# Second attention's projections: layer norms in closed form, split products, landmark means of the tokens

## The chip, the cores and the metric

The kernel runs on one core of a Trainium2 chip. The metric is the device time of one execution in microseconds. It computes with TensorE (PE, matrix products into PSUM), VectorE (DVE), ScalarE (ACT) and GpSimd (POOL); SyncE (SP) issues most transfers.

## The reference

Three layers on 2 x 48 x 48 tokens of 256 numbers, each added to its input: a neighbourhood attention, a Nystrom attention with 8 heads and 128 landmarks, and a mixture of experts. The part that matters is the second layer's beginning. Tokens are normalised twice (once by the caller, once in the layer), then projected.

```python
def _ln_t(v, eps=1e-05):
    m = jnp.mean(v, axis=-1, keepdims=True)
    s = jnp.var(v, axis=-1, keepdims=True)
    return (v - m) / jnp.sqrt(s + eps)

def _L1_attn_ref(x, gamma, beta, w_qkv, ...):      # called with _ln_t(t); t = t + the result
    mu = x.mean(-1, keepdims=True)
    var = ((x - mu) ** 2).mean(-1, keepdims=True)
    xn = (x - mu) * jax.lax.rsqrt(var + 1e-05) * gamma + beta
    q, k, v = jnp.split(xn @ w_qkv.T, 3, axis=-1)
    ...
    q_l = q.reshape(b, HEADS, M, l, DH).mean(3)    # l = 18 tokens to a landmark
    k_l = k.reshape(b, HEADS, M, l, DH).mean(3)
    ...
    return x + out                                 # out = ... @ w_out.T + b_out
```

## The kernel before

The program is a row of stages with a barrier between them: no engine enters a stage before all have left the one ahead. Within a stage each engine has its own list of instructions, run in order, with semaphores between engines. The stages are loading, the first attention's projections (`neighbourhood_qkv`), the neighbourhood attention, the second attention's projections (`nystrom_qkv`, L764), landmarks and inverse (`landmarks_and_pinv`), landmark values, output, gates, experts.

`nystrom_qkv` goes through 12 groups of 384 tokens (3 tiles of 128), six to a picture; the first two groups of a picture are written out, the others run in a hardware loop of two. SyncE loads a group into `t_in` (L804), two deep. DVE takes mean and variance (L833, L836), adds epsilon (L838), waits for GpSimd's power of -1/2 (L876) and normalises into `a_tok` (L841), then does all of it once more from `a_tok` into `xn`. GpSimd adds `t_in` and `a_tok` (L881) and the output bias (L883) into `resid`. TensorE transposes `xn` (L906) into banks 0 and 1; ScalarE evicts with gamma and beta (L958); TensorE then makes Q and K (L914, four outputs of 384 columns in banks 2 to 5) and V (L920, three tiles of 256 columns in banks 6 and 7) in fp32, which the trace records as two passes to a product. ScalarE evicts Q and K (L947) and V (L950). DVE sums Q and K over six tokens (L819), two groups behind. TensorE's order is: transposes of group g, products of group g-1. At the end DVE sums the sums (L861) and scales them (L865) into the landmark means `q_l`, `k_l`.

Ahead of the groups TensorE transposes the weights (L892, L896) and ScalarE copies them (L938, L939).

The first attention's projections are already made as split products (`split_product`, L116, its three products on L119 to L121): each operand is the sum of a float32r upper and lower part, and hi x hi, hi x lo and lo x hi are added in PSUM.

Of the kernel before, what the change touches and what calls it, by code (L numbers as in the profile page):

```python
# [13 lines left out]
F32 = mybir.dt.float32  # L14
# [749 lines left out]
def nystrom_qkv(k):  # L764
# [3 lines left out]
    with ctx:  # L768
        wqkv = sb("wqkv", [P, CH, 3 * D])

        q_sums = k.kl_z[:, :, 1:, :].rearrange("p n h m -> p n (h m)")
        k_sums = k.z_t[:, :, 1:, :].rearrange("p n h m -> p n (h m)")
        t_in = sb("t_in", [P, 2, GT, D])
        a_tok = sb("a_tok", [P, 2, GT, D])
        xn = sb("xn", [P, 2, GT, D])
        xn_t = sb("xn_t", [P, 2, CH, GRP])
        stats = sb("stats", [P, GT, 6])
        mv = sb("mv", [P, 2, GT, 2])
        ve = sb("ve", [P, 2, GT])
        rstd = sb("rstd", [P, 2, GT])  # L780
        t_landed = [sem("t_landed0"), sem("t_landed1")]
        w_transposed, w_copied = sem("w_transposed"), sem("w_copied")
        dve_step, var_ready, rstd_ready = sem("dve_step"), sem("var_ready"), sem("rstd_ready")
        a_ready, xn_ready, resid_step = sem("a_ready"), sem("xn_ready"), sem("resid_step")
        tr_done, xn_copied, summed = sem("tr_done"), sem("xn_copied"), sem("summed")
        qk_mm, qk_out, v_mm, v_out = sem("qk_mm"), sem("qk_out"), sem("v_mm"), sem("v_out")
        t_view = k.x1.rearrange("(g t p) d -> g p t d", t=GT, p=P)
        NW = 3 * D // P

        def pairs(eng):  # L790
            for b in range(B):
                for i in turns(eng, GB // 2, 1):
                    yield b, i

        with stage_block(k, "qkv1") as block:
            @block.sync
            def _(sp):
                for b, i in pairs(sp):
                    for s in range(2):
                        g = b * GB + 2 * i + s  # L800

                        wait_apart(sp, k.spare, (xn_ready, g - 1))
                        wait_apart(sp, k.spare, (resid_step, 2 * (g - 1)))
                        sp.dma_start(t_in[:, s, :, :], t_view[g]).then_inc(t_landed[s], 16)  # L804

            @block.vector
            def _(dve):
                STEPS = 4

                def link(ins, base, n):  # L810
                    ins.then_inc(dve_step, 1)
                    wait_apart(dve, k.spare, (dve_step, base + n))

                def sum_steps(g, b, gb):
# [10 lines left out]
                for b, i in pairs(dve):  # L825
                    for s in range(2):
# [3 lines left out]
                        def norm(src, dst, r, n0):  # L830

                            for t in range(GT):
                                last = nc.vector.bn_stats(stats[:, t, :], src[:, t, :])  # L833
# [1412 lines left out]
```

## Time and profile before

| | us |
|---|---|
| median of 3 runs | 1613.42 (1612.14 to 1617.14) |
| profiled execution, its time | 1614.05 |
| profiled execution, its span | 1612.1 |
| busy in the span: TensorE | 1420.3 (88%) |
| VectorE | 1054.0 (65%) |
| ScalarE | 721.3 (45%) |
| GpSimd | 414.6 (26%) |

The span goes from the first to the last instruction of the profiled execution; the run's own time is 1.95 us more. A busy share is a mean over all stages. A row of a timeline gives start, length, engine, line, operation and what it writes and reads, and in brackets how long the engine sat idle before and what released it. Several instructions of a line in a row are merged (x3). A matmul's length runs beyond the start of the next one: what one costs is the distance between starts.

### The profile page before, as it was taken

What the parts mean: (1) busy time and instruction counts of PE and PEld (TensorE: products, weight loads), DVE (VectorE), ACT (ScalarE), POOL (GpSimd) and SP (SyncE); (2) the same over time, 40 slices, a digit from 0 to 9 for tenths busy, and PEclk for the clock granted to TensorE, in tenths of its full rate; (3) what the DMA queues carried; (4) which work ended last, traced back from release to release, by engine and by line L of the source; (5) the groups of instructions that cost most, each with busy time, mean ns of one, the idle gap of its engine ahead of it and who ended that gap; (6) DMA issues with size and microseconds to landing.
All of it is one profiled execution on the core that took longest, in us unless ns stands there. A gap on an engine that the chain in (4) does not pass through costs nothing. (4 is left out here: it accounts for less than half of the span.)

```text
span 1612.1 us, 31903 instructions
## 1 busy us (share of the span) xinstructions
PE 1420.3 (88%) x10096; PEld 1221.8 (76%) x10096; DVE 1054.0 (65%) x2342; ACT 721.3 (45%) x1923; POOL 414.6 (26%) x558
## 2 busy tenths in 40 slices
PE   3992999999387767999999989999759999999998
PEld 3982776766255437996776779998359999999998
DVE  4553999999678855445663148888346656666664
ACT  3552777777133323444554146666023333334332
POOL 1002222222344416302110035554112213213110
PEclk7995999999689977999999989999879999999999
DMA  6788687775110004604640000000030100010000
GB/s 198 255 317 264 219 266 254 254 256 173 40 40 29 20 23 159 159 0 108 121 93 1 1 4 1 1 1 1 1 106 1 52 11 21 20 62 0 1 30 30
DMA packets 100541, 144.76 MB, mean 90 GB/s; under 512 B 15194, under 2 KB 86170, under 8 KB 98914
## 3 DMA queue, kind: packets, MB, share of 16 engines
q1 hardware_dynamic: 88546, 105.64, 20.0%
q0 software_dynamic: 11904, 37.97, 8.9%
q8 instruction: 49, 0.80, 0.2%
q14 instruction: 42, 0.34, 0.1%
HBM read 97.71 MB, written 44.48 MB: 88 GB/s over the span
## 5 line engine op out<-in xcount | busy, mean ns | idle before, releaser
L2045 ACT ACTIVATE moe_hid<-banks,moe_b 128x384 f32<-128x384 f32 x192 | 111.7, 582 | 268.5 <-PE banks L121 268.5
L749 ACT ACTIVATE na_probs<-banks,na_neg_max 96x252 f32<-96x252 f32 x384 | 175.7, 460 | 85.1 <-DVE na_neg_max L686 70.6
L2086 DVE CAST moe_hid_hi<-moe_hid 128x384 fp32r<-128x384 f32 x192 | 106.7, 556 | 150.3 <-ACT moe_hid L2045 148.8
L686 DVE TENSOR_REDUCE na_neg_max<-banks 96x2 f32<-96x504 f32 x192 | 128.3, 669 | 24.0 <-PE banks L598 24.0
L119 PE MATMUL banks<-moe_y_hi,moe_w_hi 128*128 128x384 f32 x384 | 132.1, 344 | 12.5 <-DVE moe_w_lo L2110 12.4
L2088 DVE TENSOR_TENSOR moe_hid_lo<-moe_hid,moe_hid_hi 128x384 fp32r<-128x384 f32 x192 | 129.4, 674 | 6.7
L119 PE MATMUL banks<-moe_hid_hi,moe_w_hi 128*128 128x384 f32 x384 | 130.3, 339 | 0.0
L120 PE MATMUL banks<-moe_y_lo,moe_w_hi 128*128 128x384 f32 x384 | 129.9, 338 | 0.0
L121 PE MATMUL banks<-moe_y_hi,moe_w_lo 128*128 128x384 f32 x384 | 129.9, 338 | 0.0
L121 PE MATMUL banks<-moe_hid_hi,moe_w_lo 128*128 128x384 f32 x384 | 129.2, 336 | 0.0
L120 PE MATMUL banks<-moe_hid_lo,moe_w_hi 128*128 128x384 f32 x384 | 129.1, 336 | 0.0
L598 PE MATMUL banks<-na_k_w,na_q_w 128*96 128x252 f32 x384 | 93.1, 328 | 33.4 <-DMA na_q_w<-hot_rows 32.5
L694 DVE COPY na_probs_t<-banks 126x384 f32<-126x384 f32 x192 | 103.0, 536 | 6.0 <-PE banks L609 5.8
L609 PE MATMUL banks<-ident,na_probs 96*126 96x96 f32 x768 | 104.2, 258 | 0.5 <-ACT na_probs L749 0.5
L609 PEld LDWEIGHTS banks<-ident,na_probs 96*126 96x126 f32 x768 | 77.5, 143 | 22.4 <-ACT na_probs L749 1.0
L119 PEld LDWEIGHTS banks<-moe_y_hi,moe_w_hi 128*128 128x128 f32 x384 | 72.8, 190 | 13.0 <-issue 12.5
L1728 ACT ACTIVATE z_t<-banks,out_neg_max 128x128 f32<-128x128 f32 x288 | 78.3, 390 | 7.4 <-DVE out_neg_max L1674 7.4
L1323 PE MATMUL banks<-lmv_probs_t,lmv_v_w 128*32 128x128 f32 x576 | 81.4, 278 | 0.0
L598 PEld LDWEIGHTS banks<-na_k_w,na_q_w 128*96 128x96 f32 x384 | 49.3, 169 | 34.1 <-DMA na_k_w<-na_bad 32.6
L914 PE MATMUL banks<-qkv_xn_t,qkv_wqkv 128*128 128x384 f32 x192 | 73.9, 545 | 0.0
L119 PEld LDWEIGHTS banks<-moe_hid_hi,moe_w_hi 128*128 128x128 f32 x384 | 72.2, 188 | 2.2 <-DVE moe_hid_lo L2088 1.6
L749 ACT ACTIVATION_READ_ACCUMULATOR na_probs<-banks,na_neg_max 96x1 f32 x384 | 73.4, 191 | 0.0
(275 smaller groups left out, 3427.9 us busy)
## 6 DMA issues: line engine op xcount, KB each, us to landing
na_k_w<-k_parts SPq DMA_DIRECT2D x24, 672.0 KB, 7.7
k_w<-k_parts POOLq DMA_DIRECT2D x48, 288.0 KB, 7.7
na_v_w<-v_pad SPq DMA_DIRECT2D x96, 126.0 KB
q_parts<-qkv_qk SPq DMA_DIRECT2D x24, 384.0 KB, 3.2
k_parts<-qkv_qk SPq DMA_DIRECT2D x24, 384.0 KB, 3.7
na_q_w<-q_parts SPq DMA_DIRECT2D x24, 384.0 KB, 6.9
moe_raw_w<-in_w SPq DMA_DIRECT2D x8, 1024.0 KB
na_k_w<-k_parts POOLq DMA_DIRECT2D x12, 672.0 KB, 6.1
```

The costliest lines, as they stand in the source:

```text
L119: nc.tensor.matmul(out, left[0], right[0], start=first, stop=False)
L120: nc.tensor.matmul(out, left[0], right[1], start=False, stop=False)
L121: return nc.tensor.matmul(out, left[1], right[0], start=False, stop=last)
L598: last = nc.tensor.matmul(banks[0:QT, S_BANK + p, e * KEYS:(e + 1) * KEYS].rearrange("p (r c) -> p r c", c=WC), q_w[:, s, h, c * QT:(c + 1 ...
L609: last = nc.tensor.transpose(banks[0:KC, T_BANK + p % 2, (NCK * e + ck) * QT:(NCK * e + ck + 1) * QT], probs[:, p % 2, e, ck * KC:(ck + 1) ...
L686: nc.vector.tensor_reduce(neg_max[:, c, 2 * p:2 * p + 2], banks[0:QT, S_BANK + p, 0:2 * KEYS].rearrange("p (e m) -> p e m", e=2), axis=AX. ...
L694: nc.vector.tensor_copy(probs_t[:, p // 2, p % 2, :], banks[0:KC, T_BANK + p % 2, 0:2 * NCK * QT]).then_inc(copied, 1)
L749: nc.scalar.activation(probs[:, p % 2, e, :], banks[0:QT, S_BANK + p, e * KEYS:(e + 1) * KEYS], ACT.Exp, bias=neg_max[:, c, h:h + 1], accu ...
L1323: last = nc.tensor.matmul(banks[0:DH, O_BANK + h % 2, 0:LM], v_w[:, h % 2, c * GT + t, :], probs_t[:, c % 2, t * P:(t + 1) * P], start=(c ...
L2045: nc.scalar.activation(hid[:, m % RAW, :], banks[:, H_BANK + m % 2, 0:GRP], ACT.Gelu, bias=b1[:, n, m:m + 1]).then_inc(h_act, 1)
L2086: nc.vector.tensor_copy(hid_hi[:, m % RING, :], hid[:, m % RAW, :]).then_inc(hid_hi_ready, 1)
L2088: nc.vector.tensor_tensor(hid_lo[:, m % RING, :], hid[:, m % RAW, :], hid_hi[:, m % RING, :].bitcast(F32), ALU.subtract).then_inc(hid_read ...
```

## The change

Only `nystrom_qkv` changes. All loops are written out.

- The two norms are one: with mean m and variance v of a token, the scale of the first is (v + eps)^-1/2 and that of both together (v(1 + eps) + eps^2)^-1/2. DVE takes the statistics once and makes two epsilon columns a tile; GpSimd raises the six columns of a group to -1/2 in one instruction; DVE makes from them `gain` and `shift`; ScalarE normalises from `t_in` (`normalised`).
- The residual sum is made by DVE from `t_in`, `gain`, `shift` and the bias, in two passes of three instructions; GpSimd has only the powers.
- gamma is multiplied into the weights once, beta's products become biases of Q, K and V, made once by TensorE. ScalarE adds the Q and K biases as it evicts, DVE adds V's.
- Weights and transposed tokens are split into float32r parts; the projections are split products.
- Landmark means are taken of the tokens: DVE sums the transposed tokens in PSUM over six, at the end over three, and TensorE multiplies the 256 sums with the Q and K weights, in fp32, at the end of the stage.

```diff
@@ -766,122 +766,157 @@
-wqkv = sb("wqkv", [P, CH, 3 * D])
+w_hi, w_lo = sb("w_hi", [P, CH, 3 * D], F32R), sb("w_lo", [P, CH, 3 * D], F32R)
+early = k.k1[:, CH:, :].rearrange("p n s -> p (n s)")
+w_raw = early[:, 0:CH * 3 * D].rearrange("p (j n) -> p j n", j=CH)
+w_scaled = early[:, CH * 3 * D:2 * CH * 3 * D].rearrange("p (j n) -> p j n", j=CH)
+beta_rows = k.xT[:, 1, SEQ:SEQ + CH * P].rearrange("p (j n) -> p j n", j=CH)
...
+xn = sb("xn", [P, GT, D])
+xt_hi, xt_lo = sb("xt_hi", [P, 2, CH, GRP], F32R), sb("xt_lo", [P, 2, CH, GRP], F32R)
+b_qk = sb("b_qk", [P, 2 * CH])
+b_v = sb("b_v", [P, D])
...
+        for g in range(NG):
+            wait(sp, xn_made, g - 1)
+            wait(sp, resid_made, g - 1)
+            sp.dma_start(t_in[:, g % 2, :, :], t_view[g]).then_inc(t_landed[g % 2], 16)
...
+        def statistics(g):
+            s = g % 2
+            dve.wait_ge(t_landed[s], 16 * (g // 2 + 1))
+            for t in range(GT):
+                last = nc.vector.bn_stats(stats[:, t, :], t_in[:, s, t, :])
+            link(last)
+            for t in range(GT):
+                last = nc.vector.bn_aggr(mv[:, s, t, :], stats[:, t, :])
+            link(last)
+            nc.vector.tensor_scalar(ve[:, s, 0, :], mv[:, s, :, 1], 1e-5, None, ALU.add)
+            nc.vector.tensor_scalar(ve[:, s, 1, :], mv[:, s, :, 1], 1.0 + 1e-5, 1e-10, ALU.mult, ALU.add).then_inc(var_ready, 1)
+        def coefficients(g):
+            s = g % 2
+            dve.wait_ge(rstd_ready, g + 1)
+            wait(dve, xn_made, g - 1)
+            nc.vector.tensor_scalar(gain[:, s, :], rstd[:, s, 0, :], 1.0, None, ALU.add)
+            nc.vector.scalar_tensor_tensor(shift[:, s, :, :], mv[:, s, :, 0].unsqueeze(1).to_broadcast([P, 2, GT]), -1.0,
+                                           rstd[:, s, :, :], ALU.mult, ALU.mult).then_inc(coef_ready, 1)
+        def residual(g):
+            s = g % 2
+            dve.wait_ge(coef_ready, g + 1)
+            for t in range(GT):
+                last = nc.vector.scalar_tensor_tensor(k.resid[:, g * GT + t, :], t_in[:, s, t, :], gain[:, s, t:t + 1],
+                                                      k.b_out1[:, :], ALU.mult, ALU.add)
+            last.then_inc(resid_half, 1)
+            dve.wait_ge(resid_half, g + 1)
+            for t in range(GT):
+                last = nc.vector.tensor_scalar(k.resid[:, g * GT + t, :], k.resid[:, g * GT + t, :], shift[:, s, 0, t:t + 1], None, ALU.add)
+            last.then_inc(resid_made, 1)
+        def lower(g):
+            s, b = g % 2, g // GB
+            dve.wait_ge(hi_ready, g + 1)
+            wait(dve, v_mm, 2 * (g - 1))
+            nc.vector.tensor_tensor(xt_lo[:, s, :, :], banks[:, 0:CH, 0:GRP], xt_hi[:, s, :, :].bitcast(F32), ALU.subtract).then_inc(lo_ready, 1)
             n = GRP // LSTEP
-            for of, to in ((k.q1, q_sums), (k.k1, k_sums)):
-                last = nc.vector.reduce_sum(to[:, b * CH:(b + 1) * CH, bass.ds(gb * n, n)],
-                                            of[:, b * CH:(b + 1) * CH, bass.ds(gb * GRP, GRP)].rearrange("p j (m l) -> p j m l", l=LSTEP),
-                                            axis=AX.X)
-            last.then_inc(summed, 1)
+            nc.vector.reduce_sum(x_sums[:, :, b, (g - b * GB) * n:(g - b * GB + 1) * n],
+                                 banks[:, 0:CH, 0:GRP].rearrange("p j (m l) -> p j m l", l=LSTEP), axis=AX.X).then_inc(summed, 1)
+        def values_out(g):
+            b, t0 = g // GB, g % GB * GT
+            if g == 0:
+                dve.wait_ge(b_v_ready, 1)
+            for i, n in enumerate((2, 1)):
+                dve.wait_ge(v_mm, 2 * g + i + 1)
+                nc.vector.tensor_tensor(k.v1[:, b * CH:(b + 1) * CH, t0 + 2 * i:t0 + 2 * i + n, :].rearrange("p j t e -> p t j e"),
+                                        banks[:, V_BANK + i, 0:n * D].rearrange("p (t j e) -> p t j e", t=n, j=CH),
+                                        b_v[:, :].rearrange("p (j e) -> p j e", j=CH).unsqueeze(1).to_broadcast([P, n, CH, P]),
+                                        ALU.add).then_inc(v_out, 1)
...
-                norm(t_in[:, s, :, :], a_tok[:, s, :, :], 0, 0).then_inc(a_ready, 1)
...
-                norm(a_tok[:, s, :, :], xn[:, s, :, :], 1, 2).then_inc(xn_ready, 1)
...
+        for j in range(CH):
+            last = nc.vector.tensor_copy(beta_rows[:, j, :], k.shift1[:, j:j + 1].to_broadcast([P, P]))
+        last.then_inc(beta_spread, 1)
+        statistics(0)
+        dve.wait_ge(w_copied, 1)
+        for j in range(CH):
+            last = nc.vector.tensor_scalar(w_scaled[:, j, :], w_raw[:, j, :], k.scale1[:, j:j + 1], None, ALU.mult)
+        last.then_inc(w_made, 1)
+        coefficients(0)
+        statistics(1)
+        dve.wait_ge(w_hi_ready, 1)
+        nc.vector.tensor_tensor(w_lo[:, :, :], w_scaled[:, :, :], w_hi[:, :, :].bitcast(F32), ALU.subtract).then_inc(w_ready, 1)
+        dve.wait_ge(bias_done, 1)
+        nc.vector.tensor_scalar(b_qk[:, 0:CH], banks[:, 5, 0:CH], QK_SCALE, None, ALU.mult)
+        nc.vector.tensor_copy(b_qk[:, CH:2 * CH], banks[:, 5, CH:2 * CH]).then_inc(bias_ready, 1)
+        nc.vector.tensor_copy(b_v[:, :], banks[:, 5, 2 * CH:2 * CH + D]).then_inc(b_v_ready, 1)
+        residual(0)
+        coefficients(1)
+        for g in range(NG):
+            lower(g)
+            if g + 1 < NG:
+                residual(g + 1)
+            if g + 2 < NG:
+                statistics(g + 2)
+            if g:
+                values_out(g - 1)
+            if g + 2 < NG:
+                coefficients(g + 2)
+        dve.wait_ge(xn_made, NG)
+        for j in range(CH):
+            last = nc.vector.tensor_tensor(w_again[:, j, :], w_hi[:, j, 0:2 * D].bitcast(F32), w_lo[:, j, 0:2 * D].bitcast(F32), ALU.add)
+        last.then_inc(w_again_ready, 1)
         dve.wait_ge(summed, NG)
-        for to, of in ((k.k_l, k_sums), (k.q_l, q_sums)):
-            for n in range(NGR):
-                last = nc.vector.reduce_sum(to[:, n, :], of[:, n, :].rearrange("p (m l) -> p m l", l=LT // LSTEP), axis=AX.X)
-        last.then_inc(summed, 1)
-        dve.wait_ge(summed, NG + 1)
-        for l in (k.k_l, k.q_l):
-            nc.vector.tensor_scalar(l[:, :, :], l[:, :, :], 1.0 / LT, None, ALU.mult)
+        nc.vector.reduce_sum(pooled, x_sums.rearrange("p j b (m l) -> p j b m l", l=LT // LSTEP), axis=AX.X).then_inc(pooled_ready, 1)
+        values_out(NG - 1)
...
-                def power(r):
-                    pool.wait_ge(var_ready, 2 * g + r + 1)
-                    nc.gpsimd.tensor_tensor(rstd[:, r, :], ve[:, r, :], k.neg_half[:, 0:GT], ALU.pow).then_inc(rstd_ready, 1)
-                power(0)
-                power(1)
-                res = k.resid[:, bass.ds(g * GT, GT), :]
-                nc.gpsimd.tensor_tensor(res, t_in[:, s, :, :], a_tok[:, s, :, :], ALU.add).then_inc(resid_step, 1)
-                wait_apart(pool, k.spare, (resid_step, 2 * g + 1))
-                nc.gpsimd.tensor_tensor(res, res, k.b_out1[:, :].unsqueeze(1).to_broadcast([P, GT, D]),
-                                        ALU.add).then_inc(resid_step, 1)
+            pool.wait_ge(var_ready, g + 1)
+            nc.gpsimd.tensor_tensor(rstd[:, s, :, :].rearrange("p r t -> p (r t)"), ve[:, s, :, :].rearrange("p r t -> p (r t)"),
+                                    k.neg_half[:, 0:1].to_broadcast([P, 2 * GT]), ALU.pow).then_inc(rstd_ready, 1)
...
+        for m in range(2 * CH):
+            for j in range(CH):
+                nc.tensor.matmul(banks[:, 5, m:m + 1], w_raw[:, j, m * P:(m + 1) * P], k.shift1[:, j:j + 1],
+                                 start=(j == 0), stop=(j == CH - 1))
+        pe.wait_ge(beta_spread, 1)
+        for j in range(CH):
+            last = nc.tensor.matmul(banks[:, 5, 2 * CH:2 * CH + D], beta_rows[:, j, :], w_raw[:, j, 2 * D:3 * D],
+                                    start=(j == 0), stop=(j == CH - 1))
+        last.then_inc(bias_done, 1)
...
-                    last = nc.tensor.matmul(banks[:, CH + m, 0:GRP], wqkv[:, j, m * P:(m + 1) * P],
-                                            xn_t[:, s, j, :], start=(j == 0), stop=(j == CH - 1))
+                    col = slice(None), j, slice(m * P, (m + 1) * P)
+                    last = split_product(nc, banks[:, CH + m, 0:GRP], (w_hi[col], w_lo[col]),
+                                         (xt_hi[:, s, j, :], xt_lo[:, s, j, :]), j == 0, j == CH - 1)
...
+                    last = split_product(nc, banks[:, V_BANK + t // 2, t % 2 * D:(t % 2 + 1) * D], (xt_hi[row], xt_lo[row]),
+                                         (w_hi[:, j, 2 * D:], w_lo[:, j, 2 * D:]), j == 0, j == CH - 1)
+                if t:
+                    last.then_inc(v_mm, 1)
+        for g in range(NG):
+            transpose(g)
+            if g:
+                project(g - 1)
+        project(NG - 1)
+        pe.wait_ge(w_again_ready, 1)
+        pe.wait_ge(pooled_ready, 1)
+        for m in range(2 * CH):
+            pe.wait_ge(qk_out, 2 * CH * (NG - 1) + m + 1)
+            for j in range(CH):
+                last = nc.tensor.matmul(banks[:, CH + m, 0:B * LM], w_again[:, j, m * P:(m + 1) * P],
+                                        pooled[:, j, :, :], start=(j == 0), stop=(j == CH - 1))
+            last.then_inc(lm_mm, 1)
...
+        def normalised(g):
+            s = g % 2
+            act.wait_ge(coef_ready, g + 1)
+            for t in range(GT):
+                last = nc.scalar.activation(xn[:, t, :], t_in[:, s, t, :], ACT.Identity, bias=shift[:, s, 1, t:t + 1],
+                                            scale=rstd[:, s, 1, t:t + 1])
+            last.then_inc(xn_made, 1)
+        def upper(g):
+            act.wait_ge(tr_done, g + 1)
+            wait(act, v_mm, 2 * (g - 1))
+            nc.scalar.copy(xt_hi[:, g % 2, :, :], banks[:, 0:CH, 0:GRP]).then_inc(hi_ready, 1)
+        def copies(g):
+            b, gb = g // GB, g % GB
+            for m in range(2 * CH):
+                act.wait_ge(qk_mm, 2 * CH * g + m + 1)
+                dst = (k.q1 if m < CH else k.k1)[:, b * CH + m % CH, gb * GRP:(gb + 1) * GRP]
+                nc.scalar.activation(dst, banks[:, CH + m, 0:GRP], ACT.Identity, bias=b_qk[:, m:m + 1],
+                                     scale=QK_SCALE if m < CH else 1.0).then_inc(qk_out, 1)
...
+        act.wait_ge(w_made, 1)
+        nc.scalar.copy(w_hi[:, :, :], w_scaled[:, :, :]).then_inc(w_hi_ready, 1)
+        normalised(0)
+        act.wait_ge(bias_ready, 1)
+        for g in range(NG):
+            upper(g)
+            if g + 1 < NG:
+                normalised(g + 1)
+            if g:
+                copies(g - 1)
+        copies(NG - 1)
+        for m in range(2 * CH):
+            act.wait_ge(lm_mm, m + 1)
+            to = k.q_l if m < CH else k.k_l
+            for b in range(B):
+                nc.scalar.activation(to[:, b * CH + m % CH, :], banks[:, CH + m, b * LM:(b + 1) * LM], ACT.Identity,
+                                     bias=b_qk[:, m:m + 1], scale=(QK_SCALE if m < CH else 1.0) / LT)
```

## Rows read from the trace of the kernel before

**Rows 1.** Busy time by stretch: us, busy us by engine, clock, DMA share, GB/s.

```profile
60.00:120.00 60.00, 57.07 (x381) 56.87 (x379) 32.30 (x59) 33.48 (x73) 0.00 (x0) 0.99 0.87 313
417.90:584.50 166.60, 119.37 (x424) 80.35 (x424) 123.09 (x274) 53.84 (x113) 64.53 (x48) 0.85 0.09 29
```

**Rows 2.** Timeline at the stage's end: start, length, engine, line, what.

```profile
584.04 0.42 DVE L865 TENSOR_SCALAR q_l<-q_l 128x512 f32<-128x512 f32 x1
585.15 0.26 POOL L1049 MEMSET pinv_ones<- 1x128 f32 x1 [21.65 <-POOLq L795]
```

**Rows 3.** Timeline of the stage's first group.

```profile
421.27 1.08 DVE L833 BATCH_NORM_STATS2 qkv_stats<-qkv_t_in 128x6 f32<-128x256 f32 x3 [8.65 <-DMA qkv_t_in<-x]
422.39 0.31 DVE L836 BATCH_NORM_AGGREGATE qkv_mv<-qkv_stats 128x2 f32<-128x6 f32 x3
422.73 0.17 DVE L838 TENSOR_SCALAR qkv_ve<-qkv_mv 128x3 f32<-128x3 f32 x1
423.06 0.89 POOL L876 TENSOR_TENSOR qkv_rstd<-qkv_ve,neg_half 128x3 f32<-128x3 f32 x1 [9.56 <-DVE qkv_ve L838]
423.09 0.63 ACT L939 COPY wout<-banks 128x512 f32<-128x512 f32 x1
423.98 1.06 DVE L841 TENSOR_SCALAR qkv_a_tok<-qkv_t_in,qkv_mv,qkv_rstd 128x256 f32<-128x256 f32 x3 [1.08 <-POOL qkv_rstd L876]
427.60 1.80 POOL L881 TENSOR_TENSOR resid<-qkv_t_in,qkv_a_tok 128x768 f32<-128x768 f32 x1
427.67 4.08 DVE L841 TENSOR_SCALAR qkv_xn<-qkv_a_tok,qkv_mv,qkv_rstd 128x256 f32<-128x256 f32 x3 [0.97 <-POOL qkv_rstd L876]
```

**Rows 4.** Timeline of TensorE, two groups in the middle.

```profile
477.64 0.88 PE L906 MATMUL banks<-ident,qkv_xn 128*128 128x128 f32 x6 [1.09 <-DVE qkv_xn L841]
478.36 5.33 PE L914 MATMUL banks<-qkv_xn_t,qkv_wqkv 128*128 128x384 f32 x16
483.52 2.75 PE L920 MATMUL banks<-qkv_wqkv,qkv_xn_t 128*128 128x256 f32 x12
490.03 0.87 PE L906 MATMUL banks<-ident,qkv_xn 128*128 128x128 f32 x6 [3.76 <-DVE qkv_xn L841]
490.74 7.02 PE L914 MATMUL banks<-qkv_xn_t,qkv_wqkv 128*128 128x384 f32 x16
```

**Rows 5.** DVE's instructions by line and form: busy us, mean ns.

```profile
L819 DVE TENSOR_REDUCE kl_z<-xT_q_yt x8 | 7.5, 940 | 0.0
L1098 DVE TENSOR_TENSOR pinv_a<-banks,pinv_mx 128x512 f32<-128x512 f32 x4 | 2.8, 691 | 0.1
L1127 DVE SCALAR_TENSOR_TENSOR pinv_poly<-banks,pinv_eyes 128x512 f32<-128x512 f32 x48 | 33.2, 692 | 25.6 <-PE banks L1172 25.6
L1127 DVE SCALAR_TENSOR_TENSOR pinv_poly<-pinv_z,pinv_eyes 128x512 f32<-128x512 f32 x24 | 18.9, 798 | 28.5 <-ACT pinv_z L1144 28.4
```

**Rows 6.** Timeline in the first attention's projections.

```profile
80.27 0.34 PE L120 MATMUL banks<-qkv_xn_lo,qkv_w_hi 128*128 128x384 f32 x1
80.45 0.33 PE L121 MATMUL banks<-qkv_xn_hi,qkv_w_lo 128*128 128x384 f32 x1
80.51 0.96 DVE L362 TENSOR_TENSOR qkv_xn_lo<-qkv_xn,qkv_xn_hi 128x768 fp32r<-128x768 f32 x1 [1.53 <-ACT qkv_xn_hi L418]
83.94 0.28 PE L119 MATMUL banks<-qkv_w_hi,qkv_xn_hi 128*128 128x256 f32 x1
84.06 0.28 PE L120 MATMUL banks<-qkv_w_lo,qkv_xn_hi 128*128 128x256 f32 x1
```

**Rows 7.** GpSimd's powers, by line and form.

```profile
L1582 POOL TENSOR_TENSOR out_rstd<-out_ve,neg_half 128x1 f32<-128x1 f32 x36 | 19.8, 549 | 30.1 <-DVE out_ve L1670 30.1
L224 POOL TENSOR_TENSOR gn_scale<-load_square,load_neg_half 128x4 f32<-128x4 f32 x1 | 1.0, 1025 | 29.9 <-DVE load_square L256 29.9
```

**Rows 8.** ScalarE's instructions, by line and form.

```profile
L418 ACT CAST qkv_xn_hi<-qkv_xn 128x768 fp32r<-128x768 f32 x12 | 10.0, 834 | 4.6 <-DVE qkv_xn L356 4.4
L2045 ACT ACTIVATE moe_hid<-banks,moe_b 128x384 f32<-128x384 f32 x192 | 111.7, 582 | 268.5 <-PE banks L121 268.5
```

More of the change, by code:

```diff
@@ L787, in nystrom_qkv @@
         t_view = k.x1.rearrange("(g t p) d -> g p t d", t=GT, p=P)
         NW = 3 * D // P
[L790 to L793, printed above, removed]
+        V_BANK = 6
         with stage_block(k, "qkv1") as block:
@@ L855, in _ @@
[L855 to L865 removed]
+                steps = 0
@@ L916, in project @@
                         last.then_inc(qk_mm, 1)
                     for t in range(GT):
-                        wait(pe, v_out, GT * g + t - 1)
+                        if t != 1:
+                            wait(pe, v_out, 2 * (g - 1) + t // 2 + 1)
                         for j in range(CH):
-                            last = nc.tensor.matmul(banks[:, 6 + (GT * s + t) % 2, 0:D], xn_t[:, s, j, t * P:(t + 1) * P],
-                                                    wqkv[:, j, 2 * D:3 * D], start=(j == 0), stop=(j == CH - 1))
@@ L922, in project @@
-                        last.then_inc(v_mm, 1)
-                for b, i in pairs(pe):
-                    for s in range(2):
-                        g = b * GB + 2 * i + s
-                        transpose(g, s)
-                        if not (isinstance(g, int) and g == 0):
-                            project(g - 1, 1 - s)
-                project(NG - 1, 1)
+                            row = slice(None), s, j, slice(t * P, (t + 1) * P)
+                            last = split_product(nc, banks[:, V_BANK + t // 2, t % 2 * D:(t % 2 + 1) * D], (xt_hi[row], xt_lo[row]),
+                                                 (w_hi[:, j, 2 * D:], w_lo[:, j, 2 * D:]), j == 0, j == CH - 1)
@@ L953, in _ @@
-                for b, i in pairs(act):
-                    for s in range(2):
-                        g = b * GB + 2 * i + s
-                        act.wait_ge(tr_done, g + 1)
-                        for j in range(CH):
-                            last = nc.scalar.activation(xn_t[:, s, j, :], banks[:, j, 0:GRP], ACT.Identity,
-                                                        bias=k.shift1[:, j:j + 1], scale=k.scale1[:, j:j + 1])
-                        last.then_inc(xn_copied, 1)
-                        if s == 1:
-                            copies(g - 1, b, 2 * i, 0)
-                        elif not (isinstance(i, int) and i == 0):
-                            copies(g - 1, b, 2 * i - 1, 1)
-                        elif b:
-                            copies(g - 1, b - 1, GB - 1, 1)
```

102 lines of the change are left out of this document (30 added, 72 removed).

## The prediction, made before the change was run

> **What bounds the kernel now.** I began with the page's slices, which show that no single engine is full around the second attention's projections, and then cut the stage out with the table of busy time by stretch: it lasts 166.6 us, from 417.9 to 584.5, and in it VectorE (DVE) is busy 123.1, TensorE (PE) 119.4, GpSimd (POOL) 64.5 and ScalarE (ACT) 53.8, with TensorE's clock at 0.85 [rows 1]. The timeline of the stage's end shows why this stretch can be priced alone: DVE's last instruction ends at 584.46, and GpSimd, idle for 21.65 us, starts the next stage at 585.15, released by the stage barrier [rows 2]. What is saved before the barrier is saved in the whole, unless the next stage slows; it is not part of the change.
>
> The timeline of the first group shows the inside. DVE works without a pause except for two waits on GpSimd's power: statistics 1.08, aggregate 0.31, epsilon 0.17, power 0.89, first norm 1.06, then the same again, and in the second round the norm takes 4.08 us for the same three instructions that took 1.06 in the first. Beside it GpSimd adds the residual (1.80 and again as long) [rows 3]. TensorE shows the group's pace: its transposes start at 477.64 and 490.03, 12.4 us apart, and the second waited 3.76 us for DVE's norm [rows 4]. Its own work, 0.88 + 5.33 + 2.75 = 8.96 us, fits in that. So DVE sets the pace, 12 groups at about 12.4 us.
>
> **The change, DVE first.** Per group it loses the second statistics, one power wait, all six norm instructions (1.06 + 4.08) and two reductions of 0.94 each [rows 3, 5]. It gets the following.
>
> - Lower part: one subtraction over 768 columns, 0.96 as in the first attention's split [rows 6], and one reduction over 768 columns, 0.94 [rows 5]. Both now read PSUM. Sum 1.90.
> - Residual: three scalar_tensor_tensor of 256 columns. The nearest row is 0.692 for 512 [rows 5]; from 0.692 at 512 to 0.96 at 768 is 1.05 ns a column, which gives 0.42. Three are 1.27. Then three tensor_scalar of 256, 0.353 each as the first norm (1.06 for three) [rows 3]. With one link between, 2.40.
> - Statistics, once: 1.08 + 0.31 + 0.17, a second epsilon instruction of 0.17, gaps of 0.04: 1.80.
> - Values out: one addition of 512 columns and one of 256 from PSUM, 0.69 [rows 5] and 0.42: 1.15 with the gap.
> - Power: it now has 6 columns. GpSimd took 549 ns for 1 column and 1025 for 4 [rows 7], 159 ns a column, so 1.34; the row of three (0.89) starts 0.16 after epsilon ends, and DVE goes on 0.03 after it [rows 3]: 1.53 from epsilon to coefficients. Values out covers 1.15 of it, 0.38 is left as a wait. If values out is late itself, the power is free.
> - Coefficients: two tiny instructions, 0.35.
>
> Sum 1.90 + 2.40 + 1.80 + 1.15 + 0.38 + 0.35 = 7.98; I take 8.0. Below, it is 7.4 if the power hides and the residual's tensor_scalar gains from having one scalar operand; above, 9.0 if links and PSUM reads each cost more.
>
> A rule speaks against the two PSUM reads. A subtraction of 512 columns from PSUM took 0.691 [rows 5], and 0.96 at 768 columns from SBUF gives 0.69 at 512 by the same slope [rows 6], so the row has no surcharge. The Trainium skill (VectorE: DVE Perf Modes, The TRN2 errata: SBUF-src ops) lists 120 fixed cycles for a PSUM source against 58 for SBUF, 65 ns more for each of two instructions here. By that page the sum would be 1.6 us longer over twelve groups; the measurement decides.
>
> **TensorE.** Split products in float32r start 0.17 apart for 384 columns and 0.12 apart for 256 in the first attention's projections [rows 6]. Per group 24 x 0.172 + 18 x 0.119 = 4.13 + 2.14 = 6.27, against 5.33 + 2.75 = 8.08 in fp32 (two passes each, 16 and 12) [rows 4]. With the transposes 7.14. So TensorE comes second, 0.9 us behind DVE. Its chain in a group also fits: transposes start when the lower part of the group before is done, the V products 5.1 us later, and they need the banks that values out frees 4.9 and 5.3 us after the same point; they may wait 0.2.
>
> **ScalarE.** Upper part 0.834 [rows 8]; three normalisations of 256 columns with pointer operands, at most the 0.582 of a 384-column one with a bias [rows 8], say 0.45: 1.35; four copies with bias at 0.582: 2.33. Sum 4.5 of 8.0. Normalising group g+1 waits for coefficients, which come last in DVE's turn, 1.9 before the next lower part ends; 1.35 + 0.1 fits, so the transposes are not late. Its queue then holds the copies of Q and K behind that wait, but TensorE needs the first of these banks only one group later. SyncE's load for group g+2 is issued when the residual of g is done, 7.6 us before its statistics; the first load landed 3.4 us after the stage began [rows 1, 3].
>
> **Prologue.** Loads land at 421.27, and the weights are copied at 423.72 (423.09 + 0.63) [rows 3]. Then in a chain: scaling the weights, two of 768 columns, 0.6 to 0.9 each, together 1.3 (425.1); upper weights on ScalarE, 1536 columns, between 0.83 and twice that [rows 8], 1.5 (426.7), covered by coefficients 0 and statistics 1 (427.3); lower weights 0.96 + 768 x 1.05 ns = 1.76 (429.1); bias copies 0.8, if TensorE has the 20 small bias passes done by then (0.23 a pass warm [rows 4], twice that cold: 428.3 to 433); residual 0 2.4; coefficients 1 0.35. The first lower part starts at about 432.7; for the bias passes I take 433.0, with 436 as the late end.
>
> **Epilogue.** From lower part 0 to lower part 10 are ten periods, 80 us: 513.0. There nothing is left for DVE to prepare, and TensorE sets the end: 1.9 for that lower part, 0.15, transposes 0.87, two projections 12.54, then the landmark products in fp32, 16 passes of 256 columns at 0.229 (2.75 / 12 [rows 4]) = 3.66, and the last two evictions, 0.8. That is 20.0, so the stage ends near 533. DVE's pooled sums (about 3.2 us after 523.4) are ready before TensorE's 528.5.
>
> **Sum.** 15.1 + 80 + 20 = 115.1 instead of 166.6: 51.5 us less. The profiled execution took 1614.05, its span 1612.1; the median of the three is 1613.42. From 1614.05 follows 1562.6, from the median 1562. I predict 1562.
>
> **Rivals.**
> (a) DVE hides the power, and TensorE paces at 7.14 plus 0.2 to 0.3 of handing over: 7.4 x 10, 6 us less: 1556. For it speaks that both engines are within 0.9 us of each other.
> (b) A longer period of 9 to 9.7, 1572 to 1579. Its mechanism is the port that DVE and GpSimd share. For it: the norm that took 1.06 alone and 4.08 beside GpSimd [rows 3]; scalar_tensor_tensor of 512 columns took 798 ns reading SBUF twice, but 692 reading PSUM [rows 5], both in a stage where GpSimd splits the keys. If the power blocks the additions of values out the whole 1.34, a period is 9.1. Against it: these additions read PSUM, and the residual's instructions, which read SBUF twice, run while GpSimd is idle. The Trainium skill (SBUF — State Buffer, SBUF: two separate sides) tells of that port as a lock held for an entire instruction, against a GpSimd operation and a DVE one in a two-port mode or with two SBUF inputs; by that page only the lower weights in the prologue could be held, once, up to 1.3 us. The same rival takes in stalls from the long unrolled streams; nothing in this stage shows one.
> (c) The other side: TensorE stays at the lower of its two levels (1.2 GHz) the whole stage. In the window its granted clock is 0.85 on average [rows 1], and after a pause of 3.76 us the projection that followed slowed [rows 4], while after 1.09 us it ran at full pace. At half pace a group costs 2 x 7.14 = 14.3; from the first transposes of group 1 at 435, twelve projections and eleven transposes take about 170, and the landmark products 7.3: the end is near 613, 29 us late: 1643. It decides from 12 us a group on. Against it: the pauses left are about 0.9 us a group, and in the first attention, where the same products fill TensorE (57.07 of 60 us), the granted clock is 0.99 [rows 1]. The Trainium skill (TensorE: Matmul & The Clock Gate, Part 1) says the lower level is the default and activity lifts it; by it the first one or two groups run slow, which DVE's pace covers.
> (d) No change: the stage's gain is handed back in a slower prologue or next stage. It would need 50 us, more than any idle stretch here.
>
> **How the numbers follow.** DVE at 7.7 to 8.5 (1558 to 1568) has 0.55, (a) 0.20, (b) 0.18, (c) 0.04, (d) 0.03. The range 1549 to 1579 takes in (a) with 7 us for a shorter prologue and (b) to its end. A measurement of this kernel can tell 0.3%, 5 us, from no change: faster 0.94, same 0.02, slower 0.04.
>
> **What would show it.** Right: DVE's lower parts 8.0 apart with one wait near 0.4 on GpSimd's power; no norm of 4 us; projections of 4.1 and 2.1 at full clock, TensorE waiting about 1 us before each transpose; the next stage's first instruction near 533.5. Wrong: TensorE waiting for ScalarE's normalisation, values out waiting for products, additions over 0.8 us beside the power, split products 0.34 apart, or a first lower part after 436.

## The result and the profile after

The changed kernel took 1545.21 us (median of 4 runs, 1543.81 to 1548.69), the kernel before 1612.78 beside it (4 runs, 1611.99 to 1617.14): a ratio of 0.957, 95% interval 0.954 to 0.9601. The forecast was 1562.0 with a range down to 1549, so the gain was larger than forecast and the time lay below the range. The profiled execution took 1546.11, its span was 1544.6.

Busy time by stretch, the changed kernel: the whole stage, then the prologue up to the first lower part, the next three turns of VectorE one by one, seven more together, and the epilogue. Columns as in [rows 1].

```profile
415.06:521.45 106.39, 100.05 (x628) 98.07 (x628) 84.92 (x251) 58.06 (x110) 17.58 (x12) 0.90 0.15 46
415.06:429.18 14.12, 10.41 (x42) 9.17 (x42) 9.17 (x34) 5.87 (x10) 4.36 (x2) 0.50 0.18 57
429.18:436.29 7.11, 5.15 (x18) 5.18 (x19) 5.57 (x21) 2.38 (x4) 1.32 (x1) 0.50 0.37 112
436.29:443.40 7.11, 7.11 (x48) 7.11 (x48) 6.49 (x22) 4.26 (x8) 1.32 (x1) 0.94 0.21 57
443.40:450.51 7.11, 7.11 (x50) 7.11 (x49) 6.50 (x22) 4.26 (x8) 1.32 (x1) 1.00 0.17 56
450.51:500.29 49.78, 49.78 (x343) 49.78 (x342) 45.47 (x143) 29.85 (x56) 9.25 (x7) 1.00 0.16 49
500.29:521.45 21.16, 20.49 (x134) 19.72 (x132) 11.72 (x21) 11.42 (x24) 0.00 (x0) 1.00 0.00 1
```

The stage lasts 106.4 us where it lasted 166.6 [rows 1]. In the third row, VectorE's first turn, TensorE still waited; in the three rows after it its busy time equals the stretch, and in the epilogue all but the last eviction. VectorE pauses some 0.6 us a turn, 0.51 of it for GpSimd's power. In the kernel before TensorE was busy 119 of 167 us. A full column does not yet show that TensorE sets the pace: a matmul's recorded length runs beyond the next start, so a pause of a tenth of a microsecond stays hidden. Which engine sets it is left to the experiments.

One turn of VectorE in the timeline answers to [rows 3]:

```profile
443.25 0.17 DVE L837 TENSOR_SCALAR qkv_gain<-qkv_rstd 128x3 f32<-128x3 f32 x1 [0.51 <-POOL qkv_rstd L918]
443.33 0.16 DVE L838 SCALAR_TENSOR_TENSOR qkv_shift<-qkv_mv,qkv_rstd 128x6 f32<-128x6 f32 x1
443.40 0.95 DVE L859 TENSOR_TENSOR qkv_xt_lo<-banks,qkv_xt_hi 128x768 fp32r<-128x768 f32 x1
444.27 0.95 DVE L861 TENSOR_REDUCE kl_z<-banks 128x128 f32<-128x768 f32 x1
445.13 1.27 DVE L846 SCALAR_TENSOR_TENSOR resid<-qkv_t_in,qkv_gain,w_lm 128x256 f32<-128x256 f32 x3
446.43 0.88 DVE L851 TENSOR_SCALAR resid<-resid,qkv_shift 128x256 f32<-128x256 f32 x3
447.23 1.07 DVE L824 BATCH_NORM_STATS2 qkv_stats<-qkv_t_in 128x6 f32<-128x256 f32 x3
448.34 0.31 DVE L827 BATCH_NORM_AGGREGATE qkv_mv<-qkv_stats 128x2 f32<-128x6 f32 x3
448.69 0.17 DVE L829 TENSOR_SCALAR qkv_ve<-qkv_mv 128x3 f32<-128x3 f32 x1
448.76 0.16 DVE L830 TENSOR_SCALAR qkv_ve<-qkv_mv 128x3 f32<-128x3 f32 x1
448.83 1.01 DVE L871 TENSOR_TENSOR v_y<-banks,qkv_b_v 128x512 f32<-128x512 f32 x2
450.36 0.17 DVE L837 TENSOR_SCALAR qkv_gain<-qkv_rstd 128x3 f32<-128x3 f32 x1 [0.51 <-POOL qkv_rstd L918]
450.51 0.95 DVE L859 TENSOR_TENSOR qkv_xt_lo<-banks,qkv_xt_hi 128x768 fp32r<-128x768 f32 x1
```

Read the starts, not the lengths: L859 at 443.40 is recorded for 0.95, but L861 starts 0.87 later. Rows start 0.08 to 0.10 before the end recorded for the one ahead, except where a semaphore links two (L846 to L851, L824 to L827, L827 to L829). The turn is 450.51 - 443.40 = 7.11.

TensorE's transposes in the timeline, which answer to [rows 4]:

```profile
431.14 1.51 PE L950 MATMUL banks<-ident,qkv_xn 128*128 128x128 f32 x6 [3.43 <-DVE kl_z L861]
440.97 0.82 PE L950 MATMUL banks<-ident,qkv_xn 128*128 128x128 f32 x6
447.94 0.82 PE L950 MATMUL banks<-ident,qkv_xn 128*128 128x128 f32 x6
454.93 0.82 PE L950 MATMUL banks<-ident,qkv_xn 128*128 128x128 f32 x6
```

The first interval is 9.83 us, at a granted clock of 0.50 and then 0.94; every later one is 6.97 to 6.99, and no row after the first shows a wait. So TensorE starts its continuous work at 431.14 and at once loses 2.8 us at the lower clock level (1.2 of 2.4 GHz). It then makes up 0.12 us a turn on VectorE, 1.2 us in ten turns, so it stays behind to the end and, by this reading, sets it.

The parts of the span, from the timelines of all profiled executions (the stage from SyncE's first load to the next stage's first VectorE instruction):

| us | ahead | stage | behind |
|---|---|---|---|
| before, four executions | 417.9, 411.9, 412.7, 415.4 | 166.9, 168.3, 166.7, 168.3 | 1027.3, 1027.0, 1029.4, 1027.3 |
| changed kernel, two | 415.1, 414.2 | 106.7, 105.3 | 1022.9, 1026.5 |
| power hidden | 411.1 | 105.5 | 1022.5 |
| TensorE warmed | 415.2 | 104.0 | 1022.8 |
| both of these | 414.1 | 102.8 | 1027.3 |
| fp32 products | 417.9 | 122.3 | 1027.7 |
| no residual additions on GpSimd | 416.7 | 133.3 | 1027.3 |
| stage held | 416.1 | 107.0 | 1027.9 |

Part of the stage's spread lies in the prologue. From the first load to the transposes of the second group, at 431.14 above, it is 16.1 us in the changed kernel's first execution and in the run with fp32 products, and 15.0 to 15.1 in the repeat and in every other variant. In the first execution the granted clock is 0.50 in the whole prologue; in the repeat it is 1.00 from 4 to 6 us behind the stage's start, and TensorE's small products for the biases, on which VectorE waited in the first execution, take 2.6 us from start to start instead of 3.4. So the variants are best compared with the repeat's 105.3.

### The profile page after: what moved, and what is told of

It reads as the page before. It is cut to its first block and busy times, and to the rows that moved or that the text cites. A ratio compares the mean times of both kernels' runs of the same rounds, so it can differ in the third digit from the quotient of the medians.

```text
span 1544.6 us, 31841 instructions
## 1 busy us (share of the span) xinstructions
PE 1392.2 (90%) x10300; PEld 1233.1 (80%) x10300; DVE 1015.6 (66%) x2319; ACT 726.4 (47%) x1920; POOL 368.9 (24%) x522
## 5 line engine op out<-in xcount | busy, mean ns | idle before, releaser
L120 PEld LDWEIGHTS banks<-moe_y_lo,moe_w_hi 128*128 128x128 f32 x384 | 73.0, 190 | 0.0
```

The source lines that it names most:

```text
L120: nc.tensor.matmul(out, left[0], right[1], start=False, stop=False)
```

## The experiments

Theory T: after the change TensorE sets the pace. Theory V, the forecast's: VectorE does, and its turn was only mis-sized.

**VectorE relieved.** The second half of the residual moves behind the statistics, where it covers the wait on GpSimd's power. SyncE's next load then waits for the first half alone, which is the last on VectorE to read the tokens.

```diff
-                    wait(sp, resid_made, g - 1)
+                    wait(sp, resid_half, g - 1)
...
                     last.then_inc(resid_half, 1)
+                def residual_shift(g):
...
                     dve.wait_ge(resid_half, g + 1)
...
                         statistics(g + 2)
+                    if g + 1 < NG:
+                        residual_shift(g + 1)
```

> The changed kernel, with DVE's wait for GpSimd's power (0.51 us a group) covered: the second half of the residual goes between the statistics and the values' eviction. Theory TensorE (since the changed kernel's 431 us it never pauses, 6.99 us a group, and sets the end): the stage stays at 106.4 within 0.4, DVE waits elsewhere. Theory VectorE (its 7.11 a group sets the pace, as predicted): the period falls to 6.6 and the stage to about 101.5.

Measured: 1547.43 against 1606.19 for the kernel before in that set of runs, ratio 0.9638 (0.9595 to 0.9681); the stage 105.5, within the changed kernel's own 105.3 to 106.7. It is 1.2 below the first execution, more than the 0.4 that T allowed; the prologue is 1.1 shorter, and against the repeat nothing is gained. The transposes stay 6.99 apart, and VectorE's freed half microsecond comes back as a wait for ScalarE's upper part, which waits for the transposes:

```profile
442.83 0.82 PE L957 MATMUL banks<-ident,qkv_xn 128*128 128x128 f32 x6
449.82 0.81 PE L957 MATMUL banks<-ident,qkv_xn 128*128 128x128 f32 x6
444.52 0.96 DVE L863 TENSOR_TENSOR qkv_xt_lo<-banks,qkv_xt_hi 128x768 fp32r<-128x768 f32 x1 [0.51 <-ACT qkv_xt_hi L1012]
451.51 0.96 DVE L863 TENSOR_TENSOR qkv_xt_lo<-banks,qkv_xt_hi 128x768 fp32r<-128x768 f32 x1 [0.53 <-ACT qkv_xt_hi L1012]
```

Theory V is out for the changed kernel: a VectorE that needs half a microsecond less a turn gains nothing.

**TensorE warmed.** 22 products of the identity with itself, written to a bank that is not yet used, fill TensorE's idle time ahead of the first projection.

```diff
+                idle_products(8)
                 pe.wait_ge(w_copied, 1)
...
                     if g:
                         project(g - 1)
+                    else:
+                        idle_products(14)
```

> The changed kernel with products of the identity with itself (results unused) where TensorE is idle in the prologue: 8 ahead of the wait for the weights, 14 behind the first transposes. The first projection took 8.7 us at a granted clock of 0.5 where later ones take 6.2. Theory TensorE: if the clock is up by then, the first projection takes 6.2 and the stage ends 1.7 us earlier (2.9 less TensorE's 0.12 a group until DVE is the later one), 104.7. Theory VectorE: stage unchanged, 106.4. If the clock does not rise earlier: 106.4 to 108 by both.

Measured: 1544.65 in the same set, ratio 0.9612 (0.9561 to 0.9662); the stage 104.0 (104.7 expected by T). The first interval falls from 9.83 to 7.10, at a granted clock of 1.00:

```profile
430.26 0.85 PE L956 MATMUL banks<-ident,qkv_xn 128*128 128x128 f32 x6 [0.95 <-DVE kl_z L861]
437.36 0.85 PE L956 MATMUL banks<-ident,qkv_xn 128*128 128x128 f32 x6
444.47 0.85 PE L956 MATMUL banks<-ident,qkv_xn 128*128 128x128 f32 x6
456.57 0.17 DVE L837 TENSOR_SCALAR qkv_gain<-qkv_rstd 128x3 f32<-128x3 f32 x1 [0.51 <-POOL qkv_rstd L918]
444.47:451.57 7.10, 7.10 (x49) 6.98 (x49) 6.49 (x21) 4.16 (x9) 1.32 (x1) 1.00 0.19 55
```

But the later intervals grow from 6.99 to 7.10, VectorE's turn, and VectorE again waits 0.51 on the power. With no late start TensorE is the faster of the two, by 0.12 us, and the pace changes hands. TensorE's busy column is as full here (7.10 of 7.10) as in the changed kernel, although it now waits for VectorE: the column alone would have named the wrong engine.

**Both together.**

> Both earlier edits together: identity products in TensorE's idle prologue, and the residual's second half moved between statistics and values out, where it covers GpSimd's power. Theory A (in the second run VectorE's own 7.10 us a group, with its wait on the power, had become the pace once TensorE's clock was up): VectorE's turn falls to about 6.6, TensorE's 6.99 sets the pace again, transposes 6.99 apart, ten of them 1.1 us shorter: the stage lasts about 102.8 instead of 103.9. Theory B (the 0.11 us a group came from handing over between the engines, not from the power): transposes stay 7.10 apart, the stage at 103.9. Theory C (VectorE alone sets the pace): 6.6 apart, about 98.9. In all three the median of times lies 2.5 to 8 us below the changed kernel's.

Measured: the stage 102.8, as theory A there expected. The transposes are 6.99 apart, the first interval 7.02, and VectorE, whose turn is now 458.92 - 452.54 = 6.38 (6.6 expected), catches up and then waits:

```profile
436.15 0.82 PE L963 MATMUL banks<-ident,qkv_xn 128*128 128x128 f32 x6
443.14 0.82 PE L963 MATMUL banks<-ident,qkv_xn 128*128 128x128 f32 x6
452.54 0.95 DVE L863 TENSOR_TENSOR qkv_xt_lo<-banks,qkv_xt_hi 128x768 fp32r<-128x768 f32 x1
458.92 0.95 DVE L863 TENSOR_TENSOR qkv_xt_lo<-banks,qkv_xt_hi 128x768 fp32r<-128x768 f32 x1
465.80 0.96 DVE L863 TENSOR_TENSOR qkv_xt_lo<-banks,qkv_xt_hi 128x768 fp32r<-128x768 f32 x1 [0.42 <-ACT qkv_xt_hi L1020]
```

In time this cannot be told from the changed kernel: 1546.57 against 1548.31 beside it, ratios 0.9582 (0.9556 to 0.9608) and 0.9583 (0.955 to 0.9616); the 2.5 us or more that were expected in the median did not come. The stage is 2.5 us shorter than the repeat's and 2.7 shorter than with the power hidden alone, 0.2% of the whole; in both cases the first interval is shorter by as much (9.44 and 9.76 there).

**The split products undone.** Q, K and V of the changed kernel as one fp32 product each of the upper parts; the lower parts are made but left out of the sums.

```diff
-                            last = split_product(nc, banks[:, CH + m, 0:GRP], (w_hi[col], w_lo[col]),
-                                                 (xt_hi[:, s, j, :], xt_lo[:, s, j, :]), j == 0, j == CH - 1)
+                        last = nc.tensor.matmul(banks[:, CH + m, 0:GRP], w_hi[col].bitcast(F32),
+                                                xt_hi[:, s, j, :].bitcast(F32), start=(j == 0), stop=(j == CH - 1))
...
```

> The changed kernel with the Q, K and V products in fp32 of the upper parts alone (the lower parts are left out of the products): two passes in place of three products. By the rows of before a group's products take 8.08 in place of 6.17. Theory TensorE: 12 x 1.9 = 23 us more, stage 129, transposes 8.9 apart. Theory VectorE: TensorE has at least 0.9 us of slack a group, so 10 to 12 us more, stage 117 to 118.

Measured: 1569.43 in a single execution, the stage 122.3, 15.6 us more than that of the changed kernel's first execution, which has the same prologue and the same first interval (9.84). TensorE's later intervals are 8.41, and VectorE waits for it:

```profile
452.22 0.82 PE L950 MATMUL banks<-ident,qkv_xn 128*128 128x128 f32 x6
452.88 5.33 PE L963 MATMUL banks<-qkv_xt_hi,qkv_w_hi 128*128 128x384 f32 x16
460.63 0.82 PE L950 MATMUL banks<-ident,qkv_xn 128*128 128x128 f32 x6
462.31 0.96 DVE L859 TENSOR_TENSOR qkv_xt_lo<-banks,qkv_xt_hi 128x768 fp32r<-128x768 f32 x1 [0.92 <-ACT qkv_xt_hi L1005]
```

Neither number expected was met. The direction is T's, the size is not: a group costs 8.41 - 6.99 = 1.42 more, eleven of them 15.6. I had priced fp32 by the recorded lengths 5.33 + 2.75 [rows 4]; from start to start the products take 8.41 - 0.66 = 7.75, not 8.08, and the split products 6.99 - 0.57 = 6.42, not 6.17.

**The port in the kernel before.** GpSimd's two additions are cut to 4 of 256 columns; a second load brings the tokens into the residual, so its other columns lack their sums. VectorE waits for both loads.

```diff
+                        sp.dma_start(k.resid[:, bass.ds(g * GT, GT), :], t_view[g]).then_inc(t_landed[s], 16)
...
-                        nc.gpsimd.tensor_tensor(res, t_in[:, s, :, :], a_tok[:, s, :, :], ALU.add)
+                        nc.gpsimd.tensor_tensor(res[:, :, 0:4], t_in[:, s, :, 0:4], a_tok[:, s, :, 0:4], ALU.add)
...
```

> The kernel before, with GpSimd's two residual additions cut to 4 of 256 columns; the tokens are brought into the residual by a second load instead, so the sums of the other columns are left out. Theory A (VectorE's second norm took 4.08 us instead of 1.06 because GpSimd's additions held the shared port): the norm takes 1.1, VectorE's turn falls from 12.4 by 3.0 to 9.4, just above TensorE's 8.96 of work, and the stage from 166.6 to about 131, so the program to about 1577. Theory B (the 4.08 comes from the norm's own operands or from the writes): the norm stays at 4.1, the turn at 12.4, the time at 1613. It prices how much of the change's gain was the port: under A some 36 of the stage's 60 us, the other 24 being instructions and passes that are gone.

Measured: 1579.2 in a single execution, the stage 133.3.

```profile
453.22 0.21 POOL L882 TENSOR_TENSOR resid<-qkv_t_in,qkv_a_tok 128x12 f32 x1
453.29 1.06 DVE L842 TENSOR_SCALAR qkv_xn<-qkv_a_tok,qkv_mv,qkv_rstd 128x256 f32<-128x256 f32 x3 [0.97 <-POOL qkv_rstd L877]
444.81 0.95 DVE L820 TENSOR_REDUCE kl_z<-xT_q_yt  x1 [1.36 <-ACT k L948]
454.26 0.95 DVE L820 TENSOR_REDUCE kl_z<-xT_q_yt  x1
```

The second norm takes 1.06 in all twelve groups, as the first always did, where it took 4.08 [rows 3], and VectorE's turn is 454.26 - 444.81 = 9.45, the 9.4 expected. So GpSimd's additions lengthened the norm. That they did it through the shared port is the forecast's reading; the run does not tell the port from another way of standing in each other's path. The stage is 2 us longer than expected; 1.0 of that is the second load ahead of the first statistics, which start 4.4 us after the stage does instead of 3.4 [rows 1, 3].

With the experiment before it this divides the gain in one order: without GpSimd's additions 167 becomes 133 (34 us); the closed form and the token means with the products still fp32, 122 (11 us); the split products, 107 (16 us). Another order would share it out differently.

**What lies outside the stage.** The changed kernel again, the kernel before three times more, and the changed kernel with two idle copies on ScalarE at the stage's end.

```diff
                         nc.scalar.activation(to[:, b * CH + m % CH, :], ..., scale=(QK_SCALE if m < CH else 1.0) / LT)
+                for s in range(2):
+                    nc.scalar.copy(xt_lo[:, s, :, :], xt_hi[:, s, :, :].bitcast(F32))
```

> The changed kernel unaltered, for the spread of its times and of its parts. The stage should last 106.6 us again to the next stage's first instruction. Of the 67.5 us by which the two profiled spans differed, some 4.6 lay behind the stage: 1022.9 us from the stage's end to the end of the program, against 1027.3 in the kernel before and 1027.0 in its second look. If that follows from the change, this run shows 1022 to 1023 again; if it differs from execution to execution, 1027 can come as well. Ahead of the stage anything from 411 to 418 us has been seen and is expected.

> The changed kernel with two more copies of 768 columns on ScalarE behind its last landmark eviction, so that the next stage begins about 1.6 us later with all else as it was. The stage should last 108.2 instead of 106.6. Behind the stage: 1022.7 if the 4.6 us found there belong to the changed kernel's products or come from none of this, 1027.4 if they depend on when the later stages fall; with one run each this can show that the phase matters, not that it does not.

> The kernel before, unchanged, for a second profile. Outside the second attention's projections the first two profiles differ by 7.3 us (2.8 ahead of the stage, 4.5 behind it), in stages whose code is the same. Theory 1 (the change has no part in that; transfers and the shared port fall differently from run to run): the stage lasts 166.6 again, and the stretches ahead of it and behind it move by some us without a pattern. Theory 2 (the faster stage makes the others faster): the stretches come out as in the first profile of before within 1 us: 417.9 ahead, 1027.6 behind.

> The kernel before once more, unaltered, to see whether the time behind the stage has two values for it as well. So far 1027.0 to 1027.7 us from the stage's end to the end in its two looks and in two of its relatives with fp32 products, and 1022.5 to 1022.9 in three looks at the changed kernel and its variants, but 1026.5 to 1027.9 in three others. If it varies from execution to execution whatever the kernel, 1022 to 1023 should come up for this kernel in some looks; if only kernels with split products can have the shorter one, it shows 1027 again.

> As the run before it: a further look at the unaltered kernel, 1022 to 1023 or 1027 us behind the stage.

The repeat of the changed kernel showed 1026.5 us behind the stage where its first execution had 1022.9, so the value is not fixed by the kernel. The held stage took 107.0 (108.2 expected), 1.5 more than the 105.5 of a run with the same prologue, and had 1027.9 behind it; since the repeat shows such a value with no hold, this run decides nothing. The kernel before showed 1027.0, 1029.4 and 1027.3 in its further executions, as in its first. 1022 to 1023 came in three of six executions with split products in this stage, in none of six without; the three come from the first two sets of runs (a set being what was measured together), and all three with split products in the third set had 1026.5 to 1027.9.

The traces show where the difference arises. Below are, for the changed kernel and then its repeat, 24 us at the start of the output stage, from 348 us behind the stage on, and the first transposes of attention output there:

```profile
869.74:893.74 24.00, 18.52 (x116) 16.29 (x117) 13.92 (x19) 12.50 (x44) 10.20 (x14) 0.93 0.03 7
888.97 0.41 PE L1698 MATMUL banks<-ident,out_o_n 128*128 128x128 f32 x2
867.56:891.56 24.00, 18.11 (x95) 14.67 (x94) 11.71 (x15) 9.95 (x35) 7.60 (x11) 0.86 0.03 7
891.30 0.42 PE L1698 MATMUL banks<-ident,out_o_n 128*128 128x128 f32 x2
```

These transposes start 367.0 to 367.2 us behind the stage in the three short executions and 371.7 to 374.3 in the nine others; from them to the end all twelve take 654.8 to 655.8. The granted clock in the 24 us is 0.93 in the three and 0.72 to 0.86 in the nine. About 1 us of the difference is there already in the inverse: its first polynomial step on VectorE (`pinv_poly` from `banks`) starts 39.6 to 39.9 us behind the stage in the three and 40.6 to 42.0 in the nine, and the clock from 14 to 40 us is 0.61 in the three and 0.54 to 0.58 in the nine. So the 4.5 us go with TensorE's clock in stages that the change does not touch. Why it falls there in one execution and not in another stays open.

The totals do not show a steady gain or loss outside the stage: in the set of the repeat the times differ by 1613.95 - 1548.31 = 65.6 us, while the mean stages differ by 167.6 - 106.0 = 61.6; in the set of the first two experiments, with stages about 62 and 64 us shorter, the times differ by only 58.8 and 61.5.

## Why the prediction was wrong, step by step

The profiled execution was put at 1562.6 and took 1546.11, 16.5 less. Of that 8.7 lies in the stage (115.1 forecast, 106.4 measured), 2.8 ahead of it and 4.4 behind it [table above]; of the rest, 0.4 lies outside the spans. The time ahead ranges over 7 us in executions that run the same instructions there, and the 4.4 behind did not come again in the repeat, so both are luck and no step's fault. The stage alone would have put the time near 1554, inside the range. But the gain in the stage was too small in the forecast, and that is the error of a step.

**The failed step: VectorE's turn, 7.98 by the sum, 7.11 measured.** Ten turns take 71.1 us (429.18 to 500.29) instead of 80, which is all of the stage's miss, the prologue (1.0 shorter) and the epilogue (1.2 longer) cancelling. By starts the terms are: lower part and reduction 1.73 (1.90 forecast), residual 2.10 (2.40), statistics 1.60 (1.80), values out 1.02 (1.15), wait on the power 0.51 (0.38), coefficients 0.15 (0.35). Nearly every instruction had its right length, and what was wrong was adding lengths. One length was wrong too: the three tensor_scalar of the residual are recorded with 0.88, not the 1.06 of the first norm; the forecast's lower edge of 7.4 had allowed for that. The Trainium skill (Perfetto Trace Analysis, Optimizing Scalar/DVE Operations) says that half of an instruction's recorded overhead, the write acknowledgement, overlaps with the next one, and puts the part that does not at about 60 ns for SBUF. The rows here agree that there is an overlap, and put the overlap at 80 to 100 ns. The kernel before showed it too, in two reductions that start 0.86 apart:

```profile
477.51 0.94 DVE L819 TENSOR_REDUCE kl_z<-xT_q_yt  x1
478.37 0.94 DVE L819 TENSOR_REDUCE z_t<-k  x1
```

**The failed choice: which engine is last.** The forecast had TensorE 0.9 us behind VectorE. With the turn at 7.11 and TensorE at 6.99 they are 0.12 apart, and the late start decides. Rival (a) named the engine but not the reason: VectorE did not hide the power, and the 0.2 to 0.3 us of handing over do not exist, since the 7.4 a group was 6.97 to 6.99, and stayed so when VectorE was relieved. TensorE's own sum was nearly right (7.14 for 6.99), with two errors of opposite sign: from start to start the transposes cost 0.57, not 0.87, and the split products 6.42, not 6.27.

**The failed cover: the first projection.** I let VectorE's pace cover TensorE's lower clock. TensorE runs at 0.50 from 429.18 to 436.29 and loses 2.8 us. Its lead of 0.12 us a turn makes up 1.2 of that by the end; the other 1.6 lengthens the stage. Warmed, the stage is 1.3 us shorter than the repeat's and 1.5 shorter than with the power hidden, where the prologue is as long. The Trainium skill's rule on the lower level as the default (TensorE: Matmul & The Clock Gate, Part 1) agrees with the row; what failed was my step behind it.

**What held.** The norm of 4 us is gone, and GpSimd's additions beside it were its cause. The power of six columns takes 1.32 (1.34 forecast), values out is not held by it, and it leaves one wait of half a microsecond. Reductions and subtractions reading PSUM take 0.95, as from SBUF [rows 5, 6], so the longer fixed cost that the Trainium skill (VectorE: DVE Perf Modes, The TRN2 errata: SBUF-src ops) gives for PSUM sources does not show here. Rival (b), a turn over 9 us by the port, needed an overlap that never falls on the path; one of its grounds was misread: the 798 ns from SBUF [rows 5] are the mean of 24 instructions with a median of 692, as from PSUM, and a longest of 1487. Rival (c)'s low clock lasted for one projection; rival (d) has nothing for it, since no run handed the gain back. The prologue ended at 14.1 us instead of 15.1, and in the repeat at 13.2. The stage's end:

```profile
517.16 3.62 PE L986 MATMUL banks<-z_t,qkv_t_in 128*128 128x256 f32 x16
520.82 0.63 ACT L1037 ACTIVATE z_t<-banks,qkv_b_qk 128x128 f32<-128x128 f32 x2 [0.24 <-PE banks L986]
521.74 0.50 DVE L1157 TENSOR_SCALAR pinv_eyes<-ident 128x128 f32<-128x128 f32 x3 [3.96 <-PEq L801]
```

The landmark products take 3.62 (3.66 forecast). The next stage opens at 521.74; 533.5 was the sign given for a right prediction.

## What to carry to other kernels

Price a busy engine's turn by distances from start to start, taken in the same trace from two neighbours of that kind; lengths added up made this turn 12% too long and hid how close the two engines were. When two engines come out as close as these (7.98 and 7.14 by the sums), add to the faster one's sum its late start and what it loses at the lower clock, and test by relieving one at a time: the one whose relief changes nothing was not the bound. Do not read the pace off TensorE's busy column. When an instruction takes four times its usual length beside GpSimd, take GpSimd's work away to see what it costs; here that was 34 us, over half of the gain.

## What the hardware showed that I had not expected

GpSimd, too, takes longer beside VectorE. In the prologue the second of GpSimd's powers, 1.32 us in every later group, is recorded for 2.77 beside a subtraction that reads SBUF twice, while that keeps its 1.75; it is 2.76 or 2.77 in all seven executions of the changed kernel and its variants:

```profile
419.98 1.60 POOL L918 TENSOR_TENSOR qkv_rstd<-qkv_ve,neg_half 128x6 f32<-128x6 f32 x1 [9.31 <-DVE qkv_ve L830]
423.73 1.75 DVE L888 TENSOR_TENSOR qkv_w_lo<-k,qkv_w_hi 128x1536 fp32r<-128x1536 f32 x1
423.90 2.77 POOL L918 TENSOR_TENSOR qkv_rstd<-qkv_ve,neg_half 128x6 f32<-128x6 f32 x1 [2.32 <-DVE qkv_ve L830]
449.00 1.32 POOL L918 TENSOR_TENSOR qkv_rstd<-qkv_ve,neg_half 128x6 f32<-128x6 f32 x1 [5.79 <-DVE qkv_ve L830]
```

The Trainium skill (SBUF — State Buffer, SBUF: two separate sides) describes the port that the two share as a lock that goes to whichever starts first. VectorE started 0.17 us earlier here; the rows agree. The first power does not fit: it is recorded for 1.47 to 1.71 in the seven executions, beside the scaling of the weights, although GpSimd had started first; what held it is not shown. The forecast had reckoned with a delay of the subtraction alone. Nothing waited for the second power, so it cost no time.
